# A Mamba-2 layer and a mixture of experts: TensorE's block loop written out, decay products moved from GpSimd to VectorE

## The diff under test

- TensorE's program calls `step` for n = 0 to 16 in Python, so that its instructions stand one after another without a loop. The other engines keep theirs.
- The exponential of the decays stays in its PSUM bank, and VectorE multiplies it there by CBM into M. GpSimd's `mix` is gone.
- VectorE takes the statistics of the next block's input near the start of the step and refines their root there, and ScalarE's root comes after the first evacuation.
- VectorE gates the first two pairs of heads ahead of convolutions 5 and 6, and the last two ahead of the rest of softplus.
- ScalarE spreads SiLUs 0 to 6 between the gates' SiLUs.

```diff
@@ -336,13 +336,6 @@
                             up.rearrange("p (o l) -> p o l", o=1).to_broadcast([P, HEADS, P]), ALU.mult).then_inc(g_a, 1)
-            def mix(n, s):
-
-                pool.wait_ge(a_l, n * 4 + s + 1)
-                pool.wait_ge(v_cb, (n + 1) * Q)
-                part = M[:, s // 2, (s % 2) * 4:(s % 2) * 4 + 4, :]
-                pool.tensor_tensor(part, part, CBM[:, s // 2, :].rearrange("p (o l) -> p o l", o=1).to_broadcast([P, 4, P]), ALU.mult).then_inc(g_m, 1)
-
             def keep(n, b):
@@ -363,8 +356,6 @@
                 step(n, b)
-                for s in range(2 * Q):
-                    mix(n, s)
                 keep(n, b)
@@ -507,7 +498,7 @@
                 else:
-                    pe.wait_ge(a_l, n * 4 + s - 1)
+                    pe.wait_ge(v_m, n * 4 + s - 1)
                 high, low = (x[:, half * 4:half * 4 + 4, :].rearrange("p h l -> p (h l)") for x in terms(n, q))
@@ -535,7 +526,7 @@
                 if four == 0:
-                    pe.wait_ge(g_m, (n + 1) * 4)
+                    pe.wait_ge(v_m, (n + 1) * 4)
                     pe.wait_ge(v_cd, (n + 1) * 2)
@@ -564,7 +555,7 @@
                 if g == 0:
-                    pe.wait_ge(a_l, n * 4 + 4)
+                    pe.wait_ge(v_m, n * 4 + 4)
                 if known(n) and n == 0 and g == 0:
@@ -644,7 +635,8 @@
             u_turn(0)
-            over_steps(pe, step)
+            for n in range(BLOCKS + 1):
+                step(n, n % 2)
             gate_turn(BLOCKS - 1)
@@ -720,12 +712,7 @@
                 act.wait_ge(p_seg, n * 4 + s + 1)
-                if s == 0:
-                    at(act, p_y, n * 2)
-                elif s == 2:
-                    at(act, p_gate, BLOCKS - 2 if known(n) and n == BLOCKS - 1 else n)
-                nc.scalar.activation(M[:, s // 2, (s % 2) * 4:(s % 2) * 4 + 4, :].rearrange("p h l -> p (h l)"), LB[s % 2][:, :], ACT.Exp
-                                     ).then_inc(a_l, 1)
+                nc.scalar.activation(LB[s % 2][:, :], LB[s % 2][:, :], ACT.Exp).then_inc(a_l, 1)
@@ -795,6 +782,8 @@
                     soft(n, 0)
+                if back and front and more:
+                    root(0, n + 1)
                 evacs(1)
@@ -818,19 +807,23 @@
                     norm2(n - 2)
-                evacs(6)
-                if front and more:
+                evacs(6, 7, 8)
+                if not back:
                     root(0, n + 1)
-                evacs(7, 8)
-                if front:
-                    for k in range(7):
-                        silu(n, b, k)
                 for g in range(4):
                     for k in (2 * g, 2 * g + 1):
+                        if front and g == 0:
+                            silu(n, b, 2 * k + 1)
+                            silu(n, b, 2 * k + 2)
+                        if front and k == 2:
+                            silu(n, b, 0)
                         if front:
...
                             out_high(k)
+                    if front and g == 0:
+                        silu(n, b, 5)
+                        silu(n, b, 6)
                     if front and g == 1:
@@ -918,10 +911,10 @@
             def stage1(n):
-                return n * 4 if known(n) and n <= 1 else n * 8 - 8
+                return n * 4 if known(n) and n <= 2 else n * 8 - 12
             def stage2(n):
-                return n * 8 + (12 if not known(n) or n < BLOCKS - 2 else 8 if n == BLOCKS - 2 else 4)
+                return n * 8 + (16 if not known(n) or n < BLOCKS - 3 else 12 if n == BLOCKS - 3 else 8 if n == BLOCKS - 2 else 4)
@@ -1076,8 +1069,18 @@
+            def mix(n, s):
+                dve.wait_ge(a_l, n * 4 + s + 1)
+                dve.wait_ge(v_cb, (n + 1) * Q)
+                if s == 0:
+                    at(dve, p_y, n * 2)
+                elif s == 2:
+                    at(dve, p_gate, BLOCKS - 2 if known(n) and n == BLOCKS - 1 else n)
+                nc.vector.tensor_tensor(M[:, s // 2, (s % 2) * 4:(s % 2) * 4 + 4, :], LB[s % 2][:, :].rearrange("p (h l) -> p h l", h=4),
+                                        CBM[:, s // 2, :].rearrange("p (o l) -> p o l", o=1).to_broadcast([P, 4, P]), ALU.mult).then_inc(v_m, 1)
+
             def cb_mask(n):
-                at(dve, g_m, n * 4)
+                at(dve, v_m, n * 4)
                 for q in range(Q):
@@ -1160,6 +1163,8 @@
                     running(m)
+                if back and front and more:
+                    norm1_stats(n + 1)
                 if front:
@@ -1167,6 +1172,8 @@
                     soft_w(n)
+                if back and front and more:
+                    norm1(n + 1)
                 if back:
@@ -1175,6 +1182,9 @@
                 convs(0)
+                if back:
+                    mix(m, 0)
+                    mix(m, 1)
                 convs(1, 2)
@@ -1182,28 +1192,34 @@
                     carry(m, c, 1)
+                if back and front:
+                    mix(m, 2)
+                    mix(m, 3)
                 if not front:
...
                 convs(3, 4)
-                if front and more:
+                if not back:
                     norm1_stats(n + 1)
                 if not front:
+                    mix(m, 2)
+                    mix(m, 3)
                     carry(m, c, 0)
...
                     norm2(n - 2)
-                convs(5, 6)
                 if back:
...
                     gated(m, c, 1)
+                convs(5, 6)
+                if back:
                     low_part(m, c, 0)
-                if front and more:
+                if not back:
                     norm1(n + 1)
                 convs(7, 8)
-                if front:
+                if not back:
                     soft_b(n, b)
@@ -1212,6 +1228,9 @@
                     gated(m, c, 3)
+                if front and back:
+                    soft_b(n, b)
+                if back:
                     low_part(m, c, 1)
...
                     x_steps(n, b, 0)
```

More of the change, by code:

```diff
@@ L191, in mixer @@
         v_ct, v_ece, g_s = sem("v_ct"), sem("v_ece"), sem("g_s")
-        v_max, a_exps, v_top, g_m, g_sq, g_part, a_gh, v_gl = (sem(x) for x in "v_max a_exps v_top g_m g_sq g_part a_gh v_gl".split())
+        v_max, a_exps, v_top, v_m, g_sq, g_part, a_gh, v_gl = (sem(x) for x in "v_max a_exps v_top v_m g_sq g_part a_gh v_gl".split())
         g_a, g_passed, v_passed = (sem(x) for x in "g_a g_passed v_passed".split())
```

## The computation

```python
# x = x + mixer(layernorm(x));  x = x + moe(layernorm(x))
zxbcdt = u @ W_in.T                        # z 1024, x 1024, B 64, C 64, dt 8
dt = softplus(dt + dt_bias)
xBC = silu(causal_conv4(xBC) + b_conv)
A_dt = -exp(A_log) * dt
Lmat = exp(segsum(A_dt))                   # decays inside a chunk, lower triangle
Y_diag = einsum('bclhn,bcshn,bhcls,bcshp->bclhp', C, B, Lmat, x * dt)
states = ...                               # carried from chunk to chunk
Y_off  = einsum('bclhn,bchpn,bhcl->bclhp', C, states, exp(A_cumsum))
g = (Y_diag + Y_off + D * x) * silu(z)
y = g * rsqrt(mean(g * g) + 1e-5) * norm_w @ W_out.T
```

## The kernel as it stood

| what | before |
|---|---|
| median of three runs (lowest to highest) | 1290.78 us (1286.02 to 1291.66) |
| the profiled execution's own time, its span | 1289.59 us, 1287.5 us |
| TensorE matmuls busy (PE) | 1092.1 us, 85% |
| VectorE busy (DVE) | 912.0 us, 71% |
| ScalarE busy (ACT) | 578.9 us, 45% |
| GpSimd busy (POOL) | 444.8 us, 35% |
| M times CBM on GpSimd, L344 | 64 times, mean 1366 ns |
| product of a 128x512 PSUM tile on VectorE, L1017 | mean 686 ns |
| one convolution step on VectorE, L1001, into XC / into BC | mean 497 / 1670 ns |
| row statistics and moments on VectorE, L908, L915, L917, per block | 1.8 us |
| refinement of their root on VectorE, L895 to L904, per block | 0.9 us |
| TensorE busy in 480 to 608 us (two blocks) | 120.5 of 128 us |

### Profiler output for the unedited kernel

One profiled execution on the slowest core, in us unless ns is written; L12 is line 12 of the kernel. 1 busy time (PEld: TensorE's weight loads), 2 busy tenths in 40 slices (PEclk: granted clock), 3 DMA queues, 4 the chain that ended last, 5 costly groups with the idle time before them and its releaser, 6 DMA issues. The chain is left out here.

```text
span 1287.5 us, 22775 instructions
## 1 busy us (share of the span) xinstructions
PE 1092.1 (85%) x7476; PEld 963.5 (75%) x7476; DVE 912.0 (71%) x2306; ACT 578.9 (45%) x1325; POOL 444.8 (35%) x322
## 2 busy tenths in 40 slices
PE   5789999989999999999999999999999772498740
PEld 4778888788888888888888888888888662475530
DVE  7786969596949694869586948696968656676530
ACT  5544545354535453545354535454544222375530
POOL 2222223222322222222222222222232421778864
PEclk9899999999989998999899989999999885588875
DMA  7000000000010000000000011010000022199975
GB/s 248 34 1 34 34 34 34 35 34 33 34 35 34 33 34 35 33 34 34 35 33 34 34 35 34 34 34 34 34 17 34 17 77 66 55 222 204 178 103 68
DMA packets 42922, 71.16 MB, mean 55 GB/s; under 512 B 7866, under 2 KB 14778, under 8 KB 42786
## 3 DMA queue, kind: packets, MB, share of 16 engines
q1 hardware_dynamic: 33490, 48.17, 10.9%
q0 software_dynamic: 9312, 21.44, 9.0%
HBM read 42.20 MB, written 28.44 MB: 55 GB/s over the span
## 5 line engine op out<-in xcount | busy, mean ns | idle before, releaser
L393 PE MATMUL bank<-uL,WH 128*128 128x256 f32 x1088 | 339.9, 312 | 49.5 <-ACT XC L703 34.4
L393 PE MATMUL bank<-uH,WL 128*128 128x256 f32 x1088 | 323.3, 297 | 0.0
L393 PE MATMUL bank<-uH,WH 128*128 128x256 f32 x1088 | 322.8, 297 | 0.0
L393 PEld LDWEIGHTS bank<-uL,WH 128*128 128x128 f32 x1088 | 221.8, 204 | 70.1 <-ACT XC L703 38.8
L393 PEld LDWEIGHTS bank<-uH,WL 128*128 128x128 f32 x1088 | 223.0, 205 | 1.4
L393 PEld LDWEIGHTS bank<-uH,WH 128*128 128x128 f32 x1088 | 223.2, 205 | 0.0
L1001 DVE SCALAR_TENSOR_TENSOR XC<-RAW,CW,XC 128x256 f32<-128x256 f32 x384 | 164.9, 497 | 0.0
L360 POOL TENSOR_TENSOR XC<-XC 128x512 f32<-128x512 f32 x48 | 62.2, 1296 | 200.6 <-ACT XC L755 199.1
L335 POOL TENSOR_TENSOR AH<-A1H,TAB 128x1024 fp32r<-128x1024 f32 x31 | 61.3, 1979 | 188.5 <-PE bank L513 175.6
L695 ACT COPY RAW<-bank 128x256 f32<-128x256 f32 x144 | 53.9, 374 | 141.4 <-PE bank L393 69.6
L719 ACT ACTIVATE SZ<-bank 128x256 f32<-128x256 f32 x128 | 45.7, 378 | 147.6 <-PE bank L393 126.6
(11 more groups left out here) (227 smaller groups left out, 2305.2 us busy)
## 6 DMA issues: line engine op xcount, KB each, us to landing
U<-u SPq DMA_DIRECT2D x16, 512.0 KB, 3.4
X<-u SPq DMA_DIRECT2D x16, 512.0 KB, 3.4
out<-X SPq DMA_DIRECT2D x16, 512.0 KB, 2.8
normed<-XN SPq DMA_DIRECT2D x16, 512.0 KB, 2.8
W<-w SPq DMA_DIRECT2D x12, 256.0 KB, 3.5
W<-w SPq DMA_DIRECT2D x24, 128.0 KB, 4.5
XC<-w_in SPq DMA_DIRECT2D x2, 512.0 KB, 6.7
XD<-w_in SPq DMA_DIRECT2D x2, 512.0 KB, 8.3
```

The costliest lines, as they stand in the source:

```text
L393: mm = nc.tensor.matmul(out, w[:, c, wcols], x[:, c, ucols], start=k == 0, stop=k == 3 * DC - 1)
```

## Timing with the edit

| what | before | after |
|---|---|---|
| median | 1290.69 us (1286.02 to 1291.66) | 1229.16 us (1228.04 to 1230.12) |
| span of the profiled execution | 1287.5 us | 1226.5 us |
| TensorE busy, granted clock over the span | 1092.1 us, 0.898 | 1053.3 us, 0.927 |
| VectorE, ScalarE, GpSimd busy | 912.0, 578.9, 444.8 us | 897.0, 582.9, 356.1 us |

The account below looks back on a forecast made before the run. The prediction held that TensorE sets the block loop's time and VectorE paces it. It summed 1290.8 - 33 (loop) - 11 (SiLUs) = 1247 us, said 1250 us because some low clock would return, and gave 1222 to 1284 us as the range.

Parts of the forecast that it names:

- The loop's back edge: TensorE's block loop: writing it out removes six gaps of 2.2 us and four low-clock spells of 5.1 us, 33 us.
- The new order of the SiLUs: TensorE's wait for the SiLUs in each block: the new order saves 0.8 us in 14 blocks, 11 us.
- The statistics and the products net nothing: VectorE ahead of convolutions 3 and 4: 5.5 us more work, 3 us back from GpSimd, root wait gone; nets nothing.
- The wait of 1.8 us ahead of the gate columns stays: TensorE in each block: convolution 4 ends near where the held evacuations now start, so this 1.8 us wait remains.
- Some of the low clock returns at other waits: TensorE's clock: some low clock comes back at other waits, so the forecast is 1250 us instead of 1247 us.
- The slower rival: VectorE gets nothing back from GpSimd; 5.5 us hold TensorE in 14 blocks, 77 us against 44 saved: 1324 us; slower 0.10.

## Looking back

### Why the direction was right and the size short

**The cause of the outcome.** The change took 61.5 us off 1290.7 us, and two of its parts did most of it. One is TensorE's loop: writing it out took off 29.7 us when made alone, and 20.4 us on top of the rest. The other is the order of SiLUs and gating: with it alone put back the changed kernel was 29.1 us slower, 1258.2 us. Before, ScalarE loaded a table and did seven groups of SiLUs, 4.3 us together, ahead of the gate whose bank TensorE needed. In both parts most of what was won is time at half clock, and not TensorE's standstills themselves. A block at a back edge was 5.8 to 7.1 us longer than the others for a gap of 2.2 to 2.6 us; a block without one went from 61.4 to 59.6 us, while its waits only fell from 2.6 to 2.2 us and 3.4 us at half clock went. Taking away that half clock alone would have won nothing: it filled time in which TensorE would else have waited for the SiLUs.

**The loop's back edge, 33 us forecast: near the measured 29.7 us of the loop alone, by two errors that nearly cancel.** The kernel before has five blocks that are 5.8 to 7.1 us longer than the others, 33.7 us together, all at a back edge; 29.7 us came off when the loop alone was written out. The forecast counted six gaps of 2.2 us and four spells of 5.1 us. There are five back edges, their gaps are 11.7 us together, and half clock stood behind all five, behind the first in a short spell, so that the profile's clock row shows only four dips. In the forecast's sum with the new order the loop was worth less, 20.4 us. In the changed kernel with its loop put back, one edge of 2.4 us was followed by full clock, and its block was only 1.2 us longer. So the step's reasoning, that the clock costs more than the gap, holds at four of the five edges in either kernel.

**The new order of the SiLUs, 11 us forecast: mis-sized.** This is the step that failed in size. It took the clock to be full outside the back edges, and counted the wait as the profile has it, 0.8 us in 14 blocks; the order of SiLUs and gating is worth 29.1 us. The wait was short only because TensorE was slow. In the kernel before it ran the two pieces ahead of the wait at 0.54 of its clock, behind a standstill of 1.84 us. With the loop alone written out, some blocks had no half clock there: TensorE did the same two pieces at 1.00 and waited 2.33 us, and in both cases the third piece began 5.43 to 5.44 us after the first. So the SiLUs held TensorE back 2.33 us per block, and 14 x 2.33 = 33 us is an estimate of the most that this term could give. Not all of it comes off, as two waits of about 1.1 us take the place of the old ones: an ordinary block went from 61.4 to 59.6 us. The 29.1 us are not this term measured, though they lie near it. With SiLUs and gating alone put back, TensorE waited 1.87 us for the SiLUs in place of 1.1 us for VectorE's low part, which made three blocks of twelve 0.7 us longer; in the nine others half clock behind the wait made it 2.2 us.

**The statistics and the products net nothing: right for the statistics, 5.2 us off for the products, and by another way than forecast.** With statistics, refinement and root at their old places the changed kernel took 1229.55 us, 0.4 us from 1229.16 us. With the products on GpSimd it took 1234.38 us, 5.2 us more, in the new order; in the old order the products on VectorE changed nothing (1260.76 us against 1261.01 us). A product from PSUM took 0.68 us on VectorE, as counted. The three steps on BC took 1.51 us for 5.55 us, 4 us back where 3 were counted, but not because GpSimd's products left alone: with the products on VectorE and only the statistics put back they took 3.24 to 4.66 us, beside GpSimd's decay operands, and with the products on GpSimd and the statistics early 3.50 us. It took both, the products away and the statistics early enough to put these steps behind the decay operands.

**The wait of 1.8 us ahead of the gate columns stays: wrong, without consequence.** The forecast had convolution 4 end near where the held evacuations started. In fact the evacuation that TensorE waits for starts 28.0 us into the block and not 29.2 us, and TensorE, held 1.1 us ahead of the decay sums, comes to the gate columns at 29.4 us and not at 28.2 us. So the wait is gone, and two of about 1.1 us stand elsewhere in the block. With the statistics put back it is there again, at 1.75 to 2.0 us per block, and the time is the same. TensorE waits for VectorE's chain once or in two pieces; the length of the block hardly depends on which.

**Some of the low clock returns at other waits: wrong.** For this the forecast was set 3 us higher. From 120 to 830 us the mean granted clock rose from 0.94 to 1.00. Only a part of that rise is time won: the half clock behind the back edges held the kernel up, and that ahead of the SiLU wait was hidden by it.

**The slower rival, VectorE ahead of TensorE by 5.5 us in every block: did not occur.** The last evacuations do wait 3.60 us for the convolutions, but TensorE spends this time in the heads.

The terms don't add up as if they were independent. The loop is worth 29.7 us with the old order and 20.4 us with the new one; the order is worth 26.6 us (1261.0 to 1234.4) or 31.6 us, as the products stand.

**On the clock gate.** The traces show TensorE at full clock while it works and at half clock in a spell behind some of its standstills. The Trainium skill, page "TensorE: Matmul & The Clock Gate", section "What's actually happening", says that the throttled state is the default and that activity releases it, and gives two states. By that rule a standstill can cost more than its own length, and the windows at 0.50 and 1.00 in these traces agree.

**On the stretched VectorE.** Beside GpSimd's operations the three BC steps, with both inputs in SBUF, took 5.55 us instead of 1.51 us. VectorE's products with one input from PSUM were not stretched: in the changed kernel 13 of those that scale B by the decays (`BD<-bank,ESUF`) ran for nine tenths of their time or more beside GpSimd's decay operands and took 680 to 683 ns, and the 6 that ran beside nothing of GpSimd 680 to 691 ns. The moved products say nothing on this, as none of the 64 ran beside an operation of GpSimd there. The Trainium skill, page "SBUF — State Buffer", section "Who interferes with whom", says that a VectorE instruction with two SBUF inputs contends with a GpSimd instruction that reads SBUF, and that one with at most one SBUF input outside certain modes does not. This case's traces agree.

**What stays open.** The SiLUs' order and the gating's order were not run apart, so their 29.1 us are not divided; that it is the SiLUs which TensorE waits for is read from the trace. Why a wait of 1.75 us was followed by full clock in one kernel and one of 1.84 us by half clock in another is not shown by any run. The count over twelve blocks is known: with both old waits in the block half clock came in all twelve, with the wait for the SiLUs and one of 1.1 us in nine, with the wait for the evacuation and at most one of 0.35 us in five, with two waits of 1.1 us in none. The 5.2 us up to the first sum of squares were not traced to one part of the change: that stretch took 115 to 123 us in the kernels run.

### What to carry to other kernels

The length of a wait is not what its removal is worth when TensorE ran at half clock just ahead of it. Take the time from the release before it to its own release, and subtract the work at full clock: here 5.4 us less 3.1 us, and not the 0.8 us of the row. That is the most that can be won; here other waits took a part of it back, and a block became 1.8 us shorter. A loop's back edge on a busy TensorE costs its gap and the half clock behind it, here up to 8.1 us for gaps of 2.1 to 2.7 us, and in one of ten cases only 1.2 us; if the other engines keep up, writing out TensorE's program alone is a cheap test. And an engine that empties a bank for TensorE should do so ahead of work that only later stages read: five of seven groups of SiLUs here. And work put ahead on VectorE can pay part of its own cost, where it moves the steps behind it out of the time in which GpSimd runs: 2.7 us put ahead cost 1.7 to 2.0 us here.

### What the runs showed that was not expected

- A standstill of TensorE of nearly the same length was followed by half clock in one place and not in another: 1.84 us and then 0.54 in the kernel before, 1.75 us and then 1.00 with the statistics put back; 2.59 us and then 0.50, 2.37 us and then 1.00 at two back edges of one run.
- A copy of three elements per partition on VectorE took 1.82 us beside GpSimd's decay operands, and 0.27 us for two elsewhere.
- Three different loads and orders of VectorE gave blocks of 59.0 to 60.5 us, with a mean granted clock of 0.99 to 1.00: the changed one, the one with the statistics late and the one with the products on GpSimd.
